# Second attention, step 1: one query group ahead of batch 3's first scores, one behind, and the query stacks placed round the maximum

**Profiler page.** How to read it: one execution, slowest core, us unless ns; L and a number is a source line. 1 busy time by engine, 2 the same in 40 slices (tenths; PEclk the granted TensorE clock), 3 DMA queues, 4 the chain that set the end, 5 groups by cost and what they waited for, 6 DMA issues and landing times.

```text
span 234.0 us, 5028 instructions
## 1 busy us (share of the span) xinstructions
PE 223.9 (96%) x1825; PEld 186.7 (80%) x1825; DVE 167.4 (72%) x433; ACT 120.5 (51%) x288; POOL 69.9 (30%) x105
## 2 busy tenths in 40 slices
PE   8999998899999999999999999999799999989994
PEld 8778888798886889888988989777578887766783
DVE  1688757898887895465555548988668889598763
ACT  2566949689753742233223224355445656757642
POOL 5625599042500308813125700360000000220200
PEclk9999999999999999999999999999979999999999
DMA  6870001000000010201202270000000000000002
GB/s 171 222 196 5 1 3 46 3 0 0 3 0 3 0 49 22 67 22 46 67 0 67 71 202 22 4 0 0 3 0 3 3 0 3 0 3 1 0 0 90
DMA packets 11868, 8.18 MB, mean 35 GB/s; under 512 B 3012, under 2 KB 11144, under 8 KB 11848
## 3 DMA queue, kind: packets, MB, share of 16 engines
q1 hardware_dynamic: 11848, 7.91, 12.4%
HBM read 5.81 MB, written 0.52 MB: 27 GB/s over the span
## 4 chain that ended last, share of the span: by engine, by line
PE 81%; ACT 8%; DVE 8%; issue 1%; POOL 0%; DVEq 0%; ACTq 0%; POOLq 0%
PE ps L676 11%; PE ps L478 9%; PE ps L850 9%; PE ps L480 8%; PE ps L479 8%; ACT probs L983 6%; PE ps L795 4%; PE ps L767 4%; PE ps L754 3%; PE ps L474 3%; PE ps L566 3%; PE ps L485 2%; PE ps L555 2%; PE ps L780 2%; PE ps L469 2%; DVE probs L1308 2%
## 5 line engine op out<-in xcount | busy, mean ns | idle before, releaser
L1040 ACT ACTIVATE kT<-ps 128x512 f32<-128x512 f32 x32 | 19.1, 598 | 47.1 <-PE ps L480 47.1
L676 PEld LDWEIGHTS ps<-w,kT 128*128 128x128 f32 x256 | 30.9, 192 | 1.3
L676 PE MATMUL ps<-w,kT 128*128 128x128 f32 x256 | 31.0, 275 | 0.0
L1384 DVE TENSOR_TENSOR kT<-ps,kT 128x512 f32<-128x512 f32 x32 | 21.8, 689 | 11.0 <-PE ps L480 8.7
L1391 DVE SCALAR_TENSOR_TENSOR x_sb<-ps,comb,x_sb 128x128 f32<-128x128 f32 x64 | 18.0, 344 | 13.5 <-PE ps L676 13.5
L478 PE MATMUL ps<-xT_hi,w_hi 128*128 128x512 f32 x64 | 26.5, 414 | 0.2 <-DVE kT L1384 0.2
L480 PE MATMUL ps<-xT_hi,w_lo 128*128 128x512 f32 x64 | 25.2, 394 | 0.0
L479 PE MATMUL ps<-xT_lo,w_hi 128*128 128x512 f32 x64 | 25.0, 391 | 0.0
L983 ACT ACTIVATE probs<-ps,negmax 128x128 f32<-128x128 f32 x64 | 22.6, 410 | 1.8 <-DVE negmax L1296 1.8
L1478 DVE TENSOR_REDUCE probs<-ps 128x8 f32<-128x1024 f32 x16 | 19.4, 1224 | 4.5 <-PE ps L754 4.3
L415 POOL TENSOR_TENSOR w_hi<-w_raw,zero 128x512 fp32r<-128x512 f32 x8 | 9.3, 1163 | 42.9 <-DMA w_raw<-in_L_ffn_W 28.2
(11 more groups left out here) (208 smaller groups left out, 512.3 us busy)
## 6 DMA issues: line engine op xcount, KB each, us to landing
w_raw<-in_L_ffn_W SPq DMA_DIRECT2D x16, 128.0 KB, 2.2
k_st<-h_a SPq DMA_DIRECT2D x12, 128.0 KB, 2.7
w<-in_L_ffn_W SPq DMA_DIRECT2D x8, 128.0 KB, 2.2
x_sb<-in_x SPq DMA_DIRECT2D x2, 256.0 KB, 5.4
ctx_sb<-in_ctx SPq DMA_DIRECT2D x2, 192.0 KB, 3.3
w_raw<-in_L_xattn_Wq SPq DMA_DIRECT2D x1, 256.0 KB, 5.3
wo<-in_L_xattn_Wo SPq DMA_DIRECT2D x1, 256.0 KB, 4.9
k_i<-in_L_ffn_k SPq DMA_DIRECT2D x1, 256.0 KB, 3.3
```

Source lines behind the costliest of these rows:

```text
L676: ins = pe.matmul(ps[:, 4 + slot, k * C:(k + 1) * C], uT[:, slot, c, k * P:(k + 1) * P], w3[:, buf, c, :], start=(c == 0), stop=(c == NH - 1))
L1040: act.activation(silu[:, c, :], ps[:, c, :], ACT.Silu).then_inc(b_silu, 1)
L1384: dve.tensor_tensor(uT[:, slot, c, :], ps[:, 2 + c, :], silu[:, c, :], ALU.mult).then_inc(b_u, 1)
```

**Old kernel.**

- median of 3 runs: 237.65 us (235.37 to 238.89)
- profiled execution, its own time: 236.75 us
- span of the profile: 234.0 us
- PE busy: 223.9 us (96%)
- DVE busy: 167.4 us (72%)
- ACT busy: 120.5 us (51%)
- PE in the chain that ended last: 81%
- step 1 of the second attention, on PE: 164.96 to about 174.4 us
- step 3 (no query pieces), on PE: 179.15 to 183.9 us

**Reference program.**

```python
q = split_heads(layernorm(x) @ Wq + bq)          # 8 x 16 heads x 128 x 8
k = split_heads(context @ Wk + bk)
v = split_heads(context @ Wv + bv)
scores = einsum('bhqd,bhkd->bhqk', q, k) / sqrt(8)
attn = softmax(scores, axis=-1)
out = einsum('bhqk,bhkd->bhqd', attn, v)
x = x + out.transpose(0, 2, 1, 3).reshape(B, S, 128) @ Wo + bo
```

**Patch.** On PE, in step 1, query piece 6 is issued ahead of the first scores of batch 3 in place of behind them; piece 7 stays behind them. On DVE, in the same step, the stack of piece 6 goes ahead of the first maximum of batch 3 and the stack of piece 7 between that maximum and the shift of batch 2; before, both stood behind that shift. ACT's program, the waits, the banks and the amount of work are as they were.

```diff
 # PE, c_step(s)
+                if s == 1:
+                    c_queries(NG + 2)
                 if s + 2 < NB:
                     c_scores(s + 2, 0)
                 if s == 1:
-                    c_queries(NG + 2)
                     c_queries(NG + 3)
                 if s + 1 < NB:
                     c_turn_max(s + 1)
 # DVE, c_step(s)
                 if s == 0:
                     c_query_stack(NG)
                     c_shift(1)
+                if s == 1:
+                    c_query_stack(NG + 2)
                 if s + 2 < NB:
                     c_top(s + 2, 0)
+                if s == 1:
+                    c_query_stack(NG + 3)
                 if s == NB - 2:
                     ln_seed_only(3, 0)
                 if s > 0 and s + 1 < NB:
                     c_shift(s + 1)
                 if s == NB - 2:
                     ln_refine(0)
-                if s == 1:
-                    c_query_stack(NG + 2)
-                    c_query_stack(NG + 3)
                 if s + 2 < NB:
                     c_top(s + 2, 1)
```

**Estimate beforehand.** The prediction took PE to set the end around the change. Filling the hole (0.95 us) plus the lost dip (1.7) less DVE's 0.2 gave about 2.4 us, from 237.65 to 235.2 us, 8 times in 10 between 233.2 and 237.6.

**Effect.** The edit saved 0.93% of the run time.

| | before | after |
|---|---|---|
| median of 18 runs each | 236.0 us | 234.0 us |
| fastest | 234.84 us | 233.40 us |
| profiled execution, its own time | 236.75 us | 234.19 us |
| span of the profile | 234.0 us | 232.1 us |
| mean granted clock of that execution | 0.992 | 1.000 |

The ratio after to before is 0.9907, with a 95% interval of 0.9885 to 0.9929: 0.9% or about 2.2 us faster.

The account below looks back on a forecast made before the run.

Parts of the forecast that it names:

- TensorE sets the end, and what the step saves arrives: PE, busy without a break through most of the ramp and following steady steps, passes step 1's saving to the end.
- The piece fills about 0.95 us of the hole: On PE ahead of batch 3's first scores, piece 6's four 0.23 us matmuls fill about 0.95 of 1.30 us idle.
- The clock's dip hangs on the hole and goes with it: The clock's fall to 0.50 some 2 us after PE's hole was expected to go once the hole shrank to about 0.35 us.
- The dip costs 1.7 us: From about 168.8 to 172.2 us, 3.4 us at half speed cost 1.7 us of PE's work.
- DVE gives back 0.2 us: Piece 6's stack delays batch 3's first maximum by about 0.7 us, and the second scores wait; counted as 0.2 us lost.
- The sum: Whole kernel: 0.95 + 1.7 - 0.2, about 2.4 us saved, taking 237.65 to 235.2 us.
- strongest way to a slower kernel: DVE becomes the path, its maximum 0.7 us late, and the dip stays under a wait broken in two: about 238.5 us.

Follow-up runs that it names:

- a third kernel: The kernel after, with one more wait on PE holding query piece 6 until batch 2's second-half maximum is done; 235.65 us, ratio 0.9946 to before.

**Why the prediction was right, and which of its terms were not.**

The change put a piece of the queries (four matmuls) into a hole of 1.30 us on TensorE ahead of batch 3's scores, and the DVE work on that piece and the next ahead of and behind batch 3's first maximum. It made the kernel 0.9% faster (ratio 0.9907, 0.9885 to 0.9929; 236.0 to 234.0 us). The main cause is that TensorE no longer waits in that step: its length fell from 9.46 to 7.01 us in the traces, and at full clock in both kernels the shortest span fell by 1.5 us, from 233.1 to 231.6. The rest is a dip of the clock that came with the hole: 20 of 31 executions of the kernel before had one (a mean clock of 0.993 or less), and none of 17 after.

- **TensorE sets the end, and what the step saves arrives.** Right. A step behind it (step 3) took 4.73 us before and 4.74 us after, and from the end of step 1 to the end of the span it was 59.58 and 59.63 us; nothing was given back.
- **The piece fills about 0.95 us of the hole.** Nearly right: it was 0.82 us. With the move on TensorE alone, the step took 7.67 us, against 8.49 us in the old order at full clock. (The old order at full clock was traced with four dummy matmuls in the hole, which left the shortest span of the kernel before, 233.1 us, as it was.) The wait in front of the scores fell from 1.30 to 0.18 us.
- **The clock's dip hangs on the hole and goes with it.** Right. With the hole filled by four dummy matmuls and nothing reordered, none of 9 executions dipped, against 20 of 31. The way back is weaker evidence: with the hole put back into the new kernel by one wait, 3 of 10 dipped, against none of 17. The Trainium skill, in "TensorE: Matmul & The Clock Gate", section "What's actually happening", says that the hardware's view of activity isn't tied to the kernel's start, so that the same kernel can meet it differently from run to run. The executions fit that, one kernel, one hole, and a dip in 20 of 31, but no run here shows that this is the reason.
- **The dip costs 1.7 us.** Mis-sized. This was reckoned as the work lost in 3.4 us at the 1.2 GHz level, as if all else stood still. In the traced execution of the kernel before it cost the step 9.46 - 8.49 = 0.97 us. At full clock the old order runs into a wait of 0.58 us for the two late stacks, and the slow clock covered that wait. In other executions the size was nearer right: seven with a mean clock of 0.993 had spans of 234.6 to 234.8 us, some 1.6 above the 233.1 at full clock; none of them was traced, so where their dip lay is open. The larger error is that it was counted in full, where only 20 of 31 executions pay it: 20/31 of 1.0 to 1.6 us is 0.6 to 1.0 us on average, an estimate.
- **DVE gives back 0.2 us.** Wrong, and in sign: this is the step that failed. The maximum did come later (with the piece early on TensorE, it began 0.70 us after the start of its scores with the stacks as before, and 1.25 us after with the stacks moved), but nothing waited for it. The prediction looked only at what the stacks delay (a maximum and a shift) and not at who waits for them: the values of batch 1 on TensorE need all eight pieces. With the stacks left behind the shift, those values waited 0.58 us and the step took 7.67 us; with the stacks round the maximum the wait is gone and it takes 7.01 us. So their placement gives 0.66 us in place of costing 0.2, once TensorE has piece 6 early. With the stacks alone moved, the kernel took 235.97 us beside 236.55 before (ratio 0.9967, 0.9921 to 1.0013), which can't be told from no change.
- **The sum.** 2.4 us was forecast and about 2.2 us measured, and that they are so near is luck, as two errors cancel: 0.82 and 0.66 us of order plus 0.6 to 1.0 us of clock, in place of 0.95 less 0.2 plus 1.7. The forecast time of 235.2 us was 1.2 us too high since it started from 237.65 us, a median of three, where over 18 runs the kernel before had 236.0.
- **What the prediction called its strongest way to a slower kernel**, a dip that stays while the delayed maximum becomes the path, didn't come: that maximum started 0.59 us after its scores had ended, and TensorE had no wait behind it.

What stays open: five of the 31 executions before had a mean clock of 0.985, about twice the loss of one dip, and no trace shows where the second lay. And four executions with a mean clock of only 0.76 to 0.90, which took some 20 to 37 us longer, are in no ratio and no count above. All four were of kernels in which the hole was filled (one of 18 after, two of ten with the move on TensorE alone, one of ten with the dummy matmuls), and none of the 69 of kernels with the hole was as slow. That is too few to tell chance from cause, but who counts the mean and not the median should know it: with its one such execution the kernel after has a mean of 236.1 us, beside 236.4 before.

**What to carry to other kernels.**

When an engine waits for a buffer, look in its own program for work that needs neither the buffer nor its releaser, and put exactly that in front; then follow the moved work's consumers on every other engine, as nearly half of the gain by order here (0.66 of 1.48 us of the step) came only when the DVE part moved with it. Before pricing a stretch at half clock, ask which waits the slow clock hides, since they come back at full speed, and in what share of the executions it comes. And list the executions by granted clock: a kernel with two groups of times has two gains to be had, and a median of three may sit in either.

**What the runs showed of the hardware.**

- Four dummy matmuls in a wait of 1.30 us, with no other change, took the kernel from 236.55 to 235.04 us in the median, and left its shortest span at 233.1 us. They cost nothing that the shortest span shows, and no dip was left in nine of its ten executions; the tenth, at 255.83 us, had a mean clock of 0.90.
- An idle time of TensorE as short as 1.30 us, with the engine busy for long stretches on both sides, was followed by a stretch at the 1.2 GHz level (granted clock 0.50) in the trace of the kernel before and in that with the stacks alone moved. It started some 2 us after the hole in the one and less than 1 us after it in the other (168.8 us behind a hole that ended at 166.91, and about 167.7 behind one that ended at 166.86). Their mean clocks were 0.992 and 0.993; 20 of 31 and 6 of 10 executions of these two kernels had 0.993 or less. In a third kernel an idle time of the same 1.30 us was followed by no such stretch in the traced execution.
- At the low level the 128x512 matmuls follow each other at 0.42 to 0.44 us, at the high one at 0.23. The Trainium skill ("TensorE: Matmul & The Clock Gate", section "Wait — 56ns, not 53.3ns?") gives 426.7 ns for the low level, and the trace agrees; its 215.7 ns for the high one is a little under the 0.23 us measured here, where each matmul has a weight load of its own, and the measurement decides.
